# Self attention with TAIL 11 instead of 15, and V loads issued before K and Q loads

## The diff under test

For the causal (self) attention TAIL becomes 11. With 16 steps and 16 pieces `step_of[k]` is then k - 11 where it was k - 15. In a unit's 16 steps, 5 late pieces of the next unit now come first (steps 0 to 4; before, one, at step 0), then the split (after step 4; before, after step 0), then 3 pieces of the unit after next at steps 5 to 7 (before 1 to 3), the turn at step 8 (before 4), and the other 8 early pieces (before 12). Ahead of the first unit 11 pieces of unit 1 are done instead of 15. The cross attention keeps TAIL 15.

In both attentions SyncE now issues a unit's V loads ahead of its K and Q loads. The V loads wait for `pv_done`, the products of the unit before; the K and Q loads for `st_done`, its scores, which come earlier.

```diff
@@ -477,7 +477,7 @@
     SBUFS = 4
     NP = len(pieces)
     SLOTS = NP + 1
-    TAIL = 15
+    TAIL = 11 if causal else 15
     KT = 3 if causal else 6
     step_of = [STEPS - TAIL + (k - NP) * STEPS / NP for k in range(NP)]
     EARLY = sum(s < 0 for s in step_of)
@@ -603,14 +603,14 @@
                 def unit(u, after, before=True):
+                    if after >= VBUFS - 1:
+                        if before:
+                            sp.wait_ge(pv_done, u.n * STEPS + RING)
+                        load_v(u.next(VBUFS - 1))
                     if after >= 3:
                         if before:
                             sp.wait_ge(st_done, u.n * STEPS + RING)
                         load_kq(u.next(3))
-                    if after >= VBUFS - 1:
-                        if before:
-                            sp.wait_ge(pv_done, u.n * STEPS + RING)
-                        load_v(u.next(VBUFS - 1))
                     if before:
                         send_out(u.next(-1))
```

## The program it belongs to

```python
# cross attention, on x and ctx
scores = jnp.einsum('bqhd,bkhd->bhqk', q, k) * scale
attn = jax.nn.softmax(scores, axis=-1)
out = jnp.einsum('bhqk,bkhd->bqhd', attn, v).reshape(B, -1, DIM)
...
# self attention, on the result
scores = jnp.einsum('bhqd,bhkd->bhqk', q, k) * scale
causal = jnp.triu(jnp.ones((S, S), bool), k=1)
scores = jnp.where(causal, -jnp.inf, scores)
attn = jax.nn.softmax(scores, axis=-1)
out = jnp.einsum('bhqk,bhkd->bhqd', attn, v)
...
h = x + _attention(_rmsnorm(x, g1), wq, wk, wv, wo)
y = h + _moe(_rmsnorm(h, g2), w_router, wg, wu, wd)
```

## Where the time went without the edit

| what | value |
|---|---|
| median of 3 runs | 3019.5 us (3017.81 to 3021.83) |
| the profiled execution | 3017.81 us, span 3016.0 us |
| granted TensorE clock, mean | 0.934 |
| PE busy | 2671.9 us (89%) |
| DVE busy | 1804.9 us (60%) |
| ACT busy | 1443.1 us (48%) |
| POOL busy | 588.8 us (20%) |
| first score matmul of the self attention | 1863.2 us |
| last score matmul of the self attention | 2181.6 us |

### One profiled run, no edit

How to read it: one execution, slowest core, us unless ns; L and a number is a source line. 1 busy time by engine, 2 the same in 40 slices (tenths; PEclk the granted TensorE clock), 3 DMA queues, 4 the chain that set the end, 5 groups by cost and what they waited for, 6 DMA issues and landing times. The chain is left out here.

```text
span 3016.0 us, 58479 instructions
## 1 busy us (share of the span) xinstructions
PE 2671.9 (89%) x14782; PEld 1364.2 (45%) x14783; DVE 1804.9 (60%) x3881; ACT 1443.1 (48%) x2927; POOL 588.8 (20%) x815
## 2 busy tenths in 40 slices
PE   6996899999989998999995995999945499999996
PEld 4664233232323232333322553555434377777775
DVE  4654888787878787878852764666533522222221
ACT  2332277676767676767772332767612022222221
POOL 2444100000000000000001443111123433333332
PEclk9998699999999999999997997999966699999998
DMA  6766755553535555554403655777565211221113
GB/s 203 227 214 176 80 63 63 58 65 51 65 46 63 63 63 63 58 68 50 54 14 101 191 180 115 158 157 154 118 175 167 86 30 31 31 33 33 32 31 75
DMA packets 496920, 279.26 MB, mean 93 GB/s; under 512 B 309520, under 2 KB 463008, under 8 KB 496512
## 3 DMA queue, kind: packets, MB, share of 16 engines
q1 hardware_dynamic: 466176, 235.90, 41.3%
q0 software_dynamic: 16192, 30.16, 5.4%
q10 hardware_dynamic: 14336, 10.63, 1.2%
HBM read 176.41 MB, written 103.57 MB: 93 GB/s over the span
## 5 line engine op out<-in xcount | busy, mean ns | idle before, releaser
L731 DVE TENSOR_REDUCE att_cross_neg_max<-att_cross_ps_s 128x1 f32<-128x401 f32 x2048 | 1031.0, 567 | 241.6 <-PE att_cross_ps_s L650 219.1
L806 ACT ACTIVATE att_cross_probs<-att_cross_ps_st 128x512 f32<-128x512 f32 (+1 forms) x1664 | 882.6, 601 | 362.4 <-PE att_cross_ps_st L669 344.4
L650 PE MATMUL att_cross_ps_s<-att_cross_k_pack,att_cross_q_pack 96*128 96x401 bf16 x2048 | 666.3, 348 | 29.1 <-DMA att_cross_q_pack<-q_parts 28.6
L669 PE MATMUL att_cross_ps_st<-att_cross_q_pack,att_cross_k_pack 99*128 99x512 bf16 (+1 forms) x1664 | 641.9, 389 | 53.4 <-issue 47.2
L684 PE MATMUL att_cross_ps_o<-att_cross_probs,att_cross_v_tiles 128*32 128x512 f32 (+1 forms) x3328 | 452.4, 616 | 0.1
L650 PEld LDWEIGHTS att_cross_ps_s<-att_cross_k_pack,att_cross_q_pack 96*128 96x128 bf16 x2048 | 203.2, 99 | 402.4 <-DVE att_cross_neg_max L731 233.1
L669 PEld LDWEIGHTS att_cross_ps_st<-att_cross_q_pack,att_cross_k_pack 99*128 99x128 bf16 (+1 forms) x1664 | 165.6, 100 | 358.1 <-ACT att_cross_probs L806 192.5
L731 DVE TENSOR_REDUCE att_self_neg_max<-att_self_ps_s 128x1 f32<-128x128 f32 (+3 forms) x512 | 221.6, 485 | 115.0 <-PE att_self_ps_s L653 112.5
L806 ACT ACTIVATE att_self_probs<-att_self_ps_st 128x256 f32<-128x256 f32 (+3 forms) x512 | 206.4, 438 | 98.3 <-PE att_self_ps_st L672 87.2
L777 POOL CAST att_cross_neg_max_parts<-att_cross_neg_max_merged 128x16 bf16<-128x16 f32 x32 | 6.3, 196 | 1209.8 <-DVE att_cross_neg_max_merged L724 1209.8
L1803 DVE COPY moe_hiddenT<-moe_ps_h 128x256 f32<-128x256 f32 x142 | 60.2, 424 | 297.0 <-PE moe_ps_h L1706 297.0
(11 more groups left out here) (222 smaller groups left out, 3038.9 us busy)
## 6 DMA issues: line engine op xcount, KB each, us to landing
att_cross_k_pack<-k_parts SPq DMA_DIRECT2D x192, 200.1 KB, 6.6
k_parts<-in_part SPq DMA_DIRECT2D x72, 256.0 KB, 3.1
in_rows<-in_ctx_dram SPq DMA_DIRECT2D x24, 512.0 KB, 4.3
v_rows<-in_v_biased SPq DMA_DIRECT2D x24, 512.0 KB, 2.9
att_cross_q_pack<-q_parts SPq DMA_DIRECT2D x192, 64.0 KB, 6.9
att_cross_v_tiles<-v_rows SPq DMA_DIRECT2D x128, 96.0 KB
att_self_k_pack<-k_parts SPq DMA_DIRECT2D x192, 64.0 KB, 2.7
att_self_q_pack<-q_parts SPq DMA_DIRECT2D x192, 64.0 KB, 2.9
```

Source lines behind the costliest of these rows:

```text
L650: mm = nc.tensor.matmul(ps_s[bank][:, 0:w], qp[v.buf][0:SROWS, j, q * P:(q + 1) * P], kp[v.buf][0:SROWS, j, s:s + w], start=True, stop=not ...
L669: mm = nc.tensor.matmul(ps_st[bank_of_step[s]][0:rows, q0:SEQ], kp[u.buf][0:MROWS, j, t * P:t * P + rows], qp[u.buf][0:MROWS, j, q0:SEQ], ...
L731: nc.vector.tensor_reduce(nmax[v.odd][:, j * QT + q, i:i + 1], ps_s[bank][:, 0:w], AX.X, ALU.max, negate=True).then_inc(s_read, 1)
L806: nc.scalar.activation(pr[0:rows, (u.odd * STEPS + s) % RING, q0:SEQ], ps_st[bank_of_step[s]][0:rows, q0:SEQ], ACT.Exp).then_inc(exp_done, 1)
```

## Expected

TensorE was taken to bound the self attention. At most 8.4 us from the stall and perhaps 1 us net at the start were counted as about 7 us gained rather than 9.4: 3012.5 us, range 3006 to 3028.

## Measured

Run time went up by 1.0%.

The changed kernel takes 3050.84 us (median of 4 runs, 3049.5 to 3056.14) against 3020.66 us before in the same comparison: a ratio of 1.0104, 95% interval 1.0087 to 1.0121. It is 1% slower. The profiled execution has a span of 3054.3 us, against 3016.0. It is one of the longer runs of the changed kernel (3056.09 us), so sums from its trace come to 38 us where the medians differ by 30.

The account below looks back on a forecast made before the run.

Parts of the forecast that it names:

- TensorE sets the pace: Self attention: TensorE's matmuls are busy 49.12 of every 50 us at full clock, VectorE and ScalarE about 35.
- its stall at the transpose: Self attention: the maxima's transpose waits for GpSimd's split; removal saves about 0.3 us a unit, at most 8.4 us.
- four pieces fewer at the start: Self attention: four maxima pieces leave the start and return in the last but one unit; perhaps 1 us net gained.
- the time of the send and that of the need: Self attention: negated maxima are sent after step 9, near 2002.8, and needed at 2005.95.
- The K and Q deadline: Self attention: last K and Q load lands near 2009, first needed about 2009.5; half a microsecond left.
- The forecast's way to the other side: Self attention: landings of 4.7 us make TensorE wait about 1 us for K and Q in most units; about 3038 us.
- I expect nothing: Cross attention: only the order of loads changes, units last some 39 us, so no effect is expected.

## Looking back

### Why the prediction was wrong

The forecast was 3012.5 us (3006 to 3028) and an improvement; the kernel took 3050.84 us, 1.04% more than before. The forecast read which engine sets the pace, the stall and the deadlines from the trace, but left out how long one small DMA takes to land, and took the landing of the others as a constant.

In this part a unit is one batch and four heads, 16 steps; its length is the distance between the first scores of two units. The maxima of a unit are sent by one DMA during the unit before; its landing is the time from ScalarE's issue to the last record of its semaphore. The numbers in the table are medians over the self attention, the times those of the whole kernel.

**The main cause.** The negated maxima of a unit arrive too late: TensorE waits for them at the first scores of 29 of the 32 units, 44.0 us in all, where it had waited 0.8 us before. In the self attention the two hunks meet at one DMA, the 12 KB of negated maxima that each unit's first scores need. TAIL 11 sends them 6.4 us into the unit instead of 3.8. V first moves the K and Q loads (12 issues, 5.6 us) from the start of the unit to just that time. TAIL 11 alone does not lose time at all; V first alone loses more (3089.1 us), but by another wait, for K and Q, and not for the maxima:

| kernel | send, us into the unit | landing, us | unit, us | time, us |
|---|---|---|---|---|
| before | 3.8 | 5.0 | 10.0 | 3020 |
| before, but the maxima sent after step 9 instead of 5 (the late send) | 6.4 | 3.4 | 10.0 | 3021.5 |
| TAIL 11 alone | 6.1 | 3.7 | 9.84 | 3014.5 |
| V first alone | 6.3 | 2.7 | 13.1 | 3089.1 |
| both hunks | 6.4 | 5.0 | 11.7 | 3050.8 |
| both, but three of a unit's six pairs of K and Q loads issued | 6.1 | 4.7 | 10.9 | 3032.7 |
| both, but one of the six pairs issued | 6.1 | 3.9 | 10.06 | 3004.5 |
| both, but K and Q first in the self attention | 6.1 | 3.7 | 9.83 | 2998.8 |

With K and Q loads in flight at the send the maxima land in 4.7 to 5.0 us, with few or none in 2.7 to 3.9. Before, the slow landing did no harm, as it had 6.2 us. In the changed kernel the send at 6.4 and the landing of 5.0 make 11.4 us, and the unit can't be shorter. Putting the self attention's order back, and nothing else, took 52 us off. Cutting the K and Q loads to a sixth took 46 us off with V first still in place, so it is those loads and not the place of the V loads. Of the 46 us a part is not the landing: with fewer loads the first piece no longer waits for K and Q, and the maxima go out 0.3 to 0.4 us sooner. With half of the loads the landing fell by only 0.3 us: the delay is not in proportion to the loads, and why isn't settled.

The page "DMA: Bandwidth & Descriptors" of the Trainium skill, section "Queues, rings and completion order", says that SyncE's and ScalarE's queues are rings on the same DMA engines, that an engine takes turns between them, and that a semaphore's increment lands only after every earlier write of that engine, across its queues. The traces fit this: in the changed kernel the last data packet of the maxima ends 3.4 us after the issue (median) and the landing is recorded 1.6 us later; with a sixth of the K and Q loads the packet ends at 3.4 us too, but the landing comes 0.5 us later. Between these two kernels, the difference lies behind the last packet. The time up to the first packet goes with another traffic: in the kernels where GpSimd issues its weight loads 0.6 or 0.7 us before the send, the first packet of the maxima starts 2.3 to 3.0 us after the send; with the late send alone and with V first alone, where they are issued 3.2 us before it, it starts after 1.4 and 1.6 us.

**How 57.5 us come together in the self attention.** TensorE's idle time ahead of the units' first scores is 44 us in all. The wait of the first piece for K and Q delays step 6 by 0.4 us a unit (3.60 us after the unit's start, 3.20 with TAIL 11 alone or with half of the K and Q loads), some 11 us. Against them stands the stall that went away, about 0.46 us a unit (step 6 at 3.66 us before), 12 to 13 us. The rest, about 15 us, is left to the clock: the granted clock was at its lower level (0.5, 1.2 GHz) for 44 us inside the stage, in eleven stretches, of which ten begin within 1.7 us of a unit's first scores, before which TensorE had waited 1.6 to 2.4 us; before, it stayed at 1.00 from unit to unit. At half clock 44 us can cost up to 22. TensorE's busy time in the stage points the same way: it grew by 19.5 us (308.9 to 328.3) for the same work. Three windows of one such place in the changed kernel; the columns are the window, its length, the busy us (instructions) of PE, PEld, DVE, ACT and POOL, the clock, the DMA share and GB/s:

```profile
1998.00:2000.00 2.00, 0.01 (x1) 0.02 (x2) 0.00 (x0) 0.00 (x0) 0.00 (x0) 0.90 1.06 174
2000.00:2002.00 2.00, 2.00 (x9) 1.09 (x10) 0.69 (x1) 0.72 (x2) 0.00 (x0) 0.50 0.26 77
2002.00:2004.00 2.00, 2.00 (x16) 0.98 (x14) 0.89 (x3) 1.59 (x3) 0.00 (x0) 0.50 0.00 0
```

TensorE is idle for 2 us and then works at 0.50; that unit took 14.8 us, where the median is 11.7.

**Step by step.**

- That TensorE sets the pace, and that its stall at the transpose would go away, was right. With TAIL 11 alone the kernel gained 5 us where the forecast had counted 8.4 for the stall: the unit fell by 0.16 us, not by 0.3. The stall itself was worth more than counted, 0.46 us a unit, but the first scores then wait for the maxima (7.4 us in all) and take up the rest.
- That four pieces fewer at the start would gain something was wrong: the first scores there wait for the maxima DMA (5.2 us after its issue in either kernel), and the last but one unit grew by 0.8 us (7.9 to 8.7 between results, with TAIL 11 alone).
- The step that failed first: for the maxima the forecast named the time of the send and that of the need, 3.2 us apart, and no landing. The trace of before had it, 5.0 us. With it the sum would have read 1.8 us of waiting a unit, some 50 us; measured were 44 us, as the send came 6.4 us into the unit and not 6.9. That the 5.0 us held at the new time was due to V first, which puts K and Q loads beside the maxima again: with TAIL 11 alone they land in 3.7 us, and the same sum would have been wrong for that kernel.
- The K and Q deadline was mis-sized. V first issues the K and Q loads later, and the first piece that reads them, at step 5, has to find them landed: the forecast left half a microsecond of slack from a median landing of 2.9 us. In the changed kernel the median is 3.6 us and the slack is gone: 0.4 us a unit. The forecast's way to the other side, 3038 us from late K and Q, had the direction but named the smaller of the two waits. With V first and TAIL 15, the waits of the units were for K and Q (57 us beyond the stage's start) and none for the maxima, and the kernel took 3089.1 us.
- "I expect nothing" from the order in the cross attention was wrong by 19 us. With V first in the cross attention alone the kernel took 3000.1 us. In the kernel before, the K and Q loads began just at the change of unit, and every fourth of these is the turn of the loop, where the engines fetch code. At such a turn TensorE idled 2.69 and 3.43 us before and 2.21 and 2.42 us in the changed kernel; fetches of 8 KB took 0.8 to 1.1 us beside the K and Q packets and 0.4 to 0.6 us without them. Six turns became 13.6 us shorter in all between results, and the first scores of the cross attention came 5.2 us earlier, where a fetch had stood behind the first loads (5.5 us of issue before). "Runtime: NRT & Kernel Launch" of the Trainium skill, section "Instruction fetch mechanics", says that a taken branch out of the loaded pages makes a DMA fetch them before the engine goes on. The trace agrees for the cross attention, with instruction packets at each turn; in the self attention of the kernel before none appears from 1915 to 2162 us, and its loop turns without a stall. That the slower fetches are what made the turns longer is read from the traces; no run changed them alone.

Not settled: how much of the landing's delay GpSimd's weight loads make (no run changed them alone), and how much the clock cost, which is a remainder here. A send that is really earlier with TAIL 11 was not measured: with the send put after step 8 instead of 9 of the changed kernel, ScalarE issued it as soon after the copy as before (0.28 us), and the kernel took 3058.7 us.

### What to carry to other kernels

When a change moves a DMA closer to its need, read its landing from the trace, however small it is, and ask which loads will be in flight at its new time: here 12 KB took 2.7 to 5.0 us, depending on the company. Two moves can meet in one transfer that neither delays alone, so try them apart, and in each stage that shares the code: here the order of loads was worth 19 us less in one attention and, with TAIL 11, 52 us more in the other. Bulk loads that have slack are best issued away from small urgent transfers and, as the cross attention suggests, away from the turn of a large loop, where code is fetched.

### What the hardware showed unexpectedly

- Waits of 1.6 to 2.4 us before a unit's first scores were often, not always, followed by 3.4 to 6.8 us at a clock of 0.5: ten times in the changed kernel and three times with half of the K and Q loads.
- The same DMA of 12 KB landed in 5.0 us with K and Q loads beside it, in 3.4 us with V loads alone beside it. With K and Q loads the data was through after 3.4 us, and the landing was recorded 1.6 us later.
- The turn of a loop over four units of 52 steps took 7 to 12 us beyond a unit's 37, and some 2 us of that depended on when other loads were issued.
